# Moving GpSimd's head rows and the lower halves, and reordering VectorE's compare and maximum, in a four-layer sparse-attention kernel

## What was changed

1. In segments of the second half (g = 1) the first four units are gathered whole, no longer only the first two.
2. `low_part` goes from VectorE (units 4 and 5 of a segment with g = 0, units 2 and 3 with g = 1) to GpSimd, both parts right behind the terms of the segment's tile 0.
3. GpSimd's rows for the head of the segment two further on are made behind tile 1 and no longer behind tile 3.
4. In each unit VectorE does the compares of this unit first, and then the maximum of the next one; both existed before, in the other order.

```diff
--- before.py
+++ after.py
@@ -978,7 +978,7 @@
         PARTS = 2
         WARM = (6, 10)
 
-        WHOLE_UNITS = (2 * CH, CH)
+        WHOLE_UNITS = (2 * CH, 2 * CH)
 
         def gathered_whole(u):
 
@@ -1673,6 +1673,9 @@
                         if tile == TILES - 2:
                             row_norm(0)
                         terms_of(tile)
+                        if r == 0:
+                            for a in range(CH):
+                                low_part(pool, nc.gpsimd, seg, a, low_ready)
                         if r == 1:
                             window_less(seg, 1)
                             own_arguments(seg)
@@ -1684,6 +1687,8 @@
                         if tile == 0:
                             for k in range(G, GROUPS):
                                 norm("head", k)
+                        if r == 1 and seg + G < SEGS:
+                            head_norm(seg + G)
                         if r == 0 and seg:
                             if has_ffn(seg - 1):
                                 norm("ffn", seg - 1)
@@ -1694,8 +1699,6 @@
                         if r == R - 1:
                             if seg and has_ffn(seg - 1) and seg - 1 + GROUPS < SEGS:
                                 norm("head", seg - 1 + GROUPS)
-                            if seg + G < SEGS:
-                                head_norm(seg + G)
                     def gap_exponential(m):
 
                         some = group(m % G)
@@ -1938,10 +1941,10 @@
                         ffn = tail is not None and has_ffn(tail)
                         if q == 0 and G <= seg <= SEGS and has_ffn(seg - 2) and s <= UNITS:
                             add_to_residual(("ff2", seg - 2, 0))
-                        largest(s + 1)
                         if now:
                             candidates(s, 0)
                             candidates(s, 1)
+                        largest(s + 1)
                         if s == UNITS + 2:
                             selected_values(UNITS - 2)
                             selected_values(UNITS - 1)
@@ -1952,8 +1955,6 @@
                         if q == 7 and ffn:
                             leaky(tail)
                         if now:
-                            if WHOLE_UNITS[seg % G] <= q < WHOLE_UNITS[seg % G] + CH:
-                                low_part(dve, nc.vector, seg, q - WHOLE_UNITS[seg % G], low_ready)
                             if q == 2:
                                 own_scores(seg, range(3))
                                 window_max(seg, 0)
```

## What the kernel has to compute

```python
# nsa(x): b, s = tokens, H = 8 heads of DH = 32, blocks of C = 4 tokens, NSEL = 2
kc, vc = kb.mean(3), vb.mean(3)                  # block means of keys and values
pc = msoftmax(q @ kc * scale, cmask)             # weights over earlier blocks
oc = pc @ vc
top_idx = top_k(where(not_own, pc, -1), 1)       # the best other block of each token and head
sk, sv = take(kb, [own, top_idx]), take(vb, [own, top_idx])
of = msoftmax(q @ sk * scale, fmask) @ sv        # own block and selected block
ow = msoftmax(q @ kw * scale) @ vw               # window of 2 tokens
o = g0 * oc + g1 * of + g2 * ow                  # sigmoid gates
x = x + o @ Wo
```

## The kernel as it stood

| | before |
|---|---|
| time, median of 3 runs | 1187.77 us (1184.29 to 1262.93) |
| profiled execution: time / span of its slowest core | 1186.9 / 1185.0 us |
| PE busy | 1065.2 us (90%) |
| VectorE (DVE) busy | 922.1 us (78%) |
| ScalarE (ACT) busy | 760.3 us (64%) |
| GpSimd (POOL) busy | 685.4 us (58%) |
| PE busy in 550 to 620 us and in 620 to 690 us | 67.27 and 65.78 us of 70 |
| DVE busy in the same stretches | 59.86 and 56.85 us |
| chain that ended last, by engine | PE 43%, DVE 31%, POOL 6%, issue 5%, ACT 4% |

### One profiled run, no edit

How to read it: one execution, slowest core, us unless ns; L and a number is a source line. 1 busy time by engine, 2 the same in 40 slices (tenths; PEclk the granted TensorE clock), 3 DMA queues, 4 the chain that set the end, 5 groups by cost and what they waited for, 6 DMA issues and landing times.

```text
span 1185.0 us, 22864 instructions; the slowest of 8 cores (1171.6 to 1185.0 us)
## 1 busy us (share of the span) xinstructions
PE 1065.2 (90%) x7530; PEld 735.1 (62%) x7530; DVE 922.1 (78%) x1801; ACT 760.3 (64%) x2365; POOL 685.4 (58%) x1072
## 2 busy tenths in 40 slices
PE   3957888999999999989999999999999998987898
PEld 1625556666676667656666666667666765654576
DVE  2353388988897898788887898989789877888686
ACT  2322667777777777668675867777777775763243
POOL 1112166666757675877768576775767677665210
PEclk9978889999999999999998999999999998998899
DMA  4000000000000000000000000000000000002000
GB/s 122 1 18 19 10 2 9 1 10 4 8 2 10 8 21 4 8 4 7 2 10 1 29 2 10 2 10 1 10 7 5 3 9 2 10 1 72 1 19 19
DMA packets 8035, 14.53 MB, mean 12 GB/s; under 512 B 1208, under 2 KB 3968, under 8 KB 7792
## 3 DMA queue, kind: packets, MB, share of 16 engines
q1 hardware_dynamic: 7920, 13.08, 3.5%
HBM read 6.80 MB, written 2.10 MB: 8 GB/s over the span
## 4 chain that ended last, share of the span: by engine, by line
PE 43%; DVE 31%; POOL 6%; issue 5%; ACT 4%; DVEq 0%; POOLq 0%; ACTq 0%
PE ps L1292 7%; DVE o_tok L1810 6%; PE ps L1331 6%; DVE hot L1747 6%; PE ps L1360 6%; DVE kv_part L996 3%; POOL own_prod L1480 2%; PE ps L1240 2%; DVE prod L1755 2%; ACT e_tok L1104 2%; DVE lg L1761 2%; PE ps L1299 2%; DVE neg_max L1738 2%; PE ps L1453 2%; DVE lg L1817 2%
## 5 line engine op out<-in xcount | busy, mean ns | idle before, releaser
L1104 ACT ACTIVATE e_tok<-ps,neg_max 128x128 f32<-128x128 f32 (+1 forms) x384 | 156.6, 423 | 90.7 <-DVE neg_max L1738 90.2
L1331 PE MATMUL ps<-kv_part,hot 128*128 128x256 f32 x1152 | 189.5, 308 | 4.2 <-DVE prod L1755 4.2
L1331 PEld LDWEIGHTS ps<-kv_part,hot 128*128 128x128 f32 x1152 | 156.6, 191 | 22.9 <-issue 15.1
L1292 PE MATMUL ps<-k_mean,big_a 32*128 32x256 f32 (+1 forms) x1024 | 154.8, 379 | 1.7 <-ACT e_tok L1104 1.1
L969 POOL TENSOR_TENSOR terms<-v_sel,pt 128x512 f32<-128x512 f32 x126 | 146.0, 1222 | 4.9
L1747 DVE TENSOR_SCALAR hot<-e_blk,e_top 128x512 bf16<-128x512 f32 x192 | 144.6, 780 | 0.9 <-ACT e_blk L1041 0.9
L1810 DVE TENSOR_REDUCE o_tok<-terms 128x256 f32<-128x1792 f32 (+1 forms) x64 | 141.5, 2211 | 0.5 <-POOL terms L1516 0.4
L1041 ACT ACTIVATE e_blk<-ps 128x512 f32<-128x512 f32 x192 | 116.7, 618 | 28.5 <-PE ps L1360 26.9
L1738 DVE TENSOR_REDUCE neg_max<-ps 128x4 f32<-128x512 f32 (+1 forms) x96 | 90.5, 942 | 55.1 <-PE ps L1299 54.7
L1360 PE MATMUL ps<-const,e_tok 128*128 128x128 f32 x768 | 124.4, 285 | 0.7 <-DVE xa L1861 0.7
L1755 DVE TENSOR_TENSOR prod<-ps,qs 128x512 f32<-128x512 f32 x128 | 87.2, 681 | 42.3 <-ACT v_sel L1163 42.3
(11 more groups left out here) (241 smaller groups left out, 2300.3 us busy)
## 6 DMA issues: line engine op xcount, KB each, us to landing
kv_prev<-kv SPq DMA_DIRECT2D x16, 254.0 KB
w<-nsa_w SPq DMA_DIRECT2D x1, 1050.0 KB
w<-nsa_w SPq DMA_DIRECT2D x2, 525.0 KB, 4.3
kv<-x SPq DMA_DIRECT2D x2, 512.0 KB, 4.6
x_store<-v_sel SPq DMA_DIRECT2D x2, 512.0 KB, 2.6
own_prod<-moe_w SPq DMA_DIRECT2D x2, 512.0 KB, 4.7
qs<-x_store SPq DMA_DIRECT2D x2, 512.0 KB, 4.6
out<-kv SPq DMA_DIRECT2D x4, 256.0 KB, 2.1
```

The costliest lines, as they stand in the source:

```text
L1104: nc.scalar.activation(e_tok[:, s % 2, h, 0:n], score(s, h), ACT.Exp, bias=max_of(s)[:, h:h + 1], accum_out=sums[:, t, 0, a * HC + h:a * H ...
L1292: last = nc.tensor.matmul(score(u, h), qT[rows, a, t * P:(t + 1) * P], k_mean[rows, seg // G % 2, a, 0:n], start=pair == 0, stop=False)
L1331: last = nc.tensor.matmul(dst, one, kv_part[:, c, part, a * HC + h, :], start=(c == 0 and part == 0), stop=(c == g and part == PARTS - 1))
```

## Expected

The prediction took TensorE to bound the attention layers, with much of its idle time at segment hand-overs. Its terms, -28 - 10 + 13 + 16 = -9 us with compare and maximum cancelling, took 1187.8 to about 1179 us, range 1159 to 1202.

## Measured

Slower: a run takes 0.84% more time than it did.

The changed kernel took 1196.09 us (median of 10 runs) against 1188.13 us for the kernel before (median of its 10 runs): a ratio of 1.0084, 95% interval 1.0063 to 1.0104. It became 0.8% slower, about 8 to 10 us, by a change that took 51 us of work from VectorE. The ratio, unlike the medians, leaves out runs in which the cores of one die ran at a lower clock throughout.

What follows compares the result with a forecast made beforehand.

Steps and rivals of the forecast that it cites:

- The bound: In the attention layers TensorE is busy 65.8 to 67.3 us of every 70, leaving 3 to 4 us idle per segment.
- The head rows: At segment hand-overs, moving GpSimd's head rows behind tile 1 saves 2 us in each of 14 segments, 28 us.
- The emptier VectorE: VectorE loses 32 subtractions, 55.1 us of work; being in the chain at segment ends, this saves 10 us.
- Compare and maximum: The earlier compare ends at most 20.5 us of TensorE waits but delays the maximum ScalarE awaits; counted as cancelling.
- The whole products: On TensorE, 64 more products taken whole, at 0.53 us against 0.33 us for a pair of halves, cost 13 us.
- The subtractions behind tile 0: On GpSimd, ahead of feed-forward rows and the next tile's differences, they cost 1 us in each of 16 segments, 16 us.
- The strongest other side: Later maximum delays exponentials 0.5 us in most of 128 units; TensorE waits for half, +32 us, giving about 1211 us.

## Looking back

### Why the prediction was wrong

The prediction was 1179 us, from a sum of five terms; 1196.09 us were measured, and the direction was wrong.

**The main cause.** The loss is that of the new order, the compare ahead of the maximum, on top of lower halves made by GpSimd. With the maximum first again and all else changed, the ratio to the kernel before was 1.0010 instead of 1.0084. What happens is in the first-half segments. VectorE's mask (a small addition that hides a tile's first block) and its compare wait for a running GpSimd instruction to end: beside GpSimd's two subtractions the mask took 2.36 us instead of 0.38, and 0.19 us when it was made a reduction. With the compare next in the list, the maximum comes last, the exponentials come late, and TensorE stands still 1.7 us in one piece. In nearly all of these segments its granted clock then fell from 2.4 to 1.2 GHz, mostly for 6.8 us. On core 0 those segments lost 19.9 us together, while the others gained 8.1. Seven matmuls of no use put into the gap took the falls on core 0 from 7 to 1, each first-half segment without feed-forward net from 60.5 to 58.2 us, and the time to 1191.74 us; so the clock is a part of the loss, not all of it.

The two changes do each other harm. Put into the kernel before alone, the new order gave a ratio of 0.9932: it lengthened the first-half segments of core 0 by 9.3 us but shortened the others by 10.5. On top of the whole products and GpSimd's halves it lengthened the first by 17.4 us and shortened the others by 4.2, and the ratio went from 1.0090 to 1.0157 without the head rows' move, and from 1.0010 to 1.0084 with it, so some 0.7%, or 8 us, lost in either case. This does not make the halves on GpSimd the one thing to undo: given back to VectorE, all else changed, they left the time at 1197.14 us, a ratio of 1.0091. That kernel still has the three other parts of the change. Alone these gave 0.9932 (order), 1.0078 (head rows) and 1.0058 (whole products), multiplied 1.0068, so by this estimate most of its loss is in parts that lose by themselves.

**The bound.** That TensorE bounds the layers held; so a gap of 1.7 us in it was paid nearly in full, and by the clock a second time (3.6 us in each first-half segment without feed-forward net).

**The head rows, 28 us to be gained.** The step that failed worst. Two us in each of 14 segments were counted from VectorE's wait of 3.09 us for GpSimd. The wait was real and went away, but TensorE, which sets the time, gained little by it: with the rows moved alone, the seven stretches of core 0 into a first-half segment took 402.9 us instead of 406.0, and the seven out of one 426.4 instead of 419.7. The kernel became slower, 1197.23 us and a ratio of 1.0078. A GpSimd product of 1.81 us had come to stand beside the compares (1.78 us instead of 0.87), and TensorE waited 1.55 us for them instead of 0.64; on the two slowest cores the clock fell in addition. Within the change the move does help: taken back, the ratio rose from 1.0084 to 1.0157, so it gave about 9 us there, a third of what was predicted.

**The emptier VectorE, 10 us to be gained.** 51 us of its work went, but GpSimd took 74.9 us for it, and held up VectorE's other instructions meanwhile. The whole products and the halves on GpSimd together gave 1.0090, no better than the whole products alone, 1.0058. That the engines hold each other up was no term of the sum, though the trace of the kernel before had its signs: the mask took 0.24 us at its shortest and 1.3 us beside a GpSimd product, and the subtraction 1.22 us in one place on VectorE and 1.72 us in the mean.

**Compare and maximum, counted as cancelling.** This term was put at nothing, and it decided the sign. Alone the new order gained 0.7%, in the changed kernel it cost 0.7%. Whether it is a gain depends on how long the instructions ahead of the maximum last at that moment, and the prediction treated these as fixed.

**The whole products, 13 us lost.** Right in sign, and too large. A gather with them took 2.78 us against 2.14 us with halves in the trace of before, 0.64 us in 16 units or 10 us; alone, with VectorE's halves made two units later, they cost 0.6%, 7 us.

**The subtractions behind tile 0, 16 us lost.** They took 2.36 us each instead of the 2 us estimated, but they did not delay what the prediction named: TensorE's wait for the feed-forward rows fell from 1.27 to 0.27 us. What they delayed was VectorE, the engine that they had been taken from.

**The strongest other side.** The later maximum was named, with 1211 us, as a delay of 0.5 us in most of 128 units. It was a delay of about 2.5 us (2.0 by the mask, 0.5 by the compare) in one unit of every first-half segment, and the fall of the clock behind it was missing altogether.

Three things stay open. First, what decides whether the clock falls behind a gap. Neither the length nor the place does it alone: in the changed kernel the gap of 1.7 us at the same instruction was followed by a fall of 6.8 us (60.5 us for the segment), of 3.4 us (58.9) or by none (58.2), and in the kernel before with the new order a gap of 1.92 us one unit later brought a fall in one segment and none in another. Second, which part turns the order's effect. No kernel had GpSimd's halves without the whole products, and none had the whole products and the moved head rows without the new order and without GpSimd's halves; so by the ratios the turn belongs to the whole products and the halves together, and to the halves by the timelines. Third, what the mask's wait costs by itself. With the mask made a reduction and the maximum first, the kernel took 1181.04 us instead of 1190.68, but it gained 7.1 us of core 0's layers where the mask waits 1.3 us in the kernel before too, and nothing beside GpSimd's subtractions; the kernel before with that reduction was not run.

### What to carry to other kernels

- Before work is moved from VectorE to GpSimd, look at which VectorE instructions will run beside it. A `tensor_scalar` in SBUF may last as long as GpSimd's instruction does, while a reduction and the maximum taken from PSUM went on beside it; what the path hangs on should not be queued behind the former.
- A reordering has no value of its own: the same lines gave 0.7% in one kernel and cost 0.7% in its neighbour. Test parts of a bundle one by one and also with one left out.
- Where TensorE bounds the time, ask of each gap whether the granted clock falls behind it; the fall here cost more (2.2 us) than the gap (1.4 us).
- When a run removes a wait by another form of an instruction, look at every place where that instruction stands. Here the mask's other wait, which the kernel before has too, gave what was gained in the layers.

### What the runs showed of the hardware

- The length of GpSimd's single instructions seems to matter beside their sum: beside a row of short ones (0.8 us each, one of them stretched to 1.3 us by the compares) two compares took 0.87 us, beside one of 1.81 us they took 1.78 us. This was read at one place.
- A gap of 1.72 us on TensorE was followed by 3.4 to 6.8 us at half the granted clock in nearly every first-half segment of the changed kernel, and by none in two of core 5; with 1.67 us of matmuls of no use in the gap the segments of core 0 without feed-forward net had no fall. The Trainium skill, page "TensorE: Matmul & The Clock Gate", section "HAM oscillation — how this bites in real kernels", describes TensorE falling back to the lower clock through waits between bursts of matmuls; the trace agrees as to the fall, while the gap of 1.69 us in the kernel before, which brought none, shows that the length of a gap alone does not decide it.
- On two cores of one execution the granted clock was 0.81 for most of the time from 1121 us on, and the stage behind the layers took about 103 us instead of 93.
